# Self attention with scores and max products in 64-row tiles of the array, and value products of two key tiles together

### What is the reference?

```python
q = split_heads(holo_linear(x, basis_q, phase_q, amp_q))   # 2 x 16 heads x 1024 x 16
k = split_heads(holo_linear(x, basis_k, phase_k, amp_k))
v = split_heads(holo_linear(x, basis_v, phase_v, amp_v))
attn = jnp.einsum('bhqd,bhkd->bhqk', q, k) * scale
attn = jax.nn.softmax(attn, axis=-1)
out = jnp.einsum('bhqk,bhkd->bhqd', attn, v)
...
x = _layernorm(x + attention(x))
```

### What does the change do?

The stacks become four: `q_pairs` and `k_pairs` hold the four largest products of parts in 64 rows, `q_rest` and `k_rest` the two others and the max rows in 34. Each stands twice, in rows 0 to 63 and in rows 64 to 127. A score half is two matmuls into one bank, a max half one matmul over the 64 rows of pairs alone, and neighbours in the order lie in different row halves. The value products of two key tiles follow each other. The scores have three banks, shared with the two transposes; the turned outputs and max rows leave them by ScalarE, GpSimd does the final multiplication, and the max pass runs five key tiles ahead. The `probs` buffer moves into `G.AT`.

```diff
+STACK_A, STACK_B = 4 * DH, 2 * DH + 2
+ROW_B = 2 * DH
+TURN_UNITS = ["S00", "S01", "S10", "S11", "S20", "S21", "OUT", "S30", "S31", "S40", "S41", "MAX",
+              "S50", "S51", "S60", "S61", "S70", "S71"]
+def load_slot(sp, n, G, q_a, k_a, q_b, k_b, ready):
+    r = n.ring()
+    q = G.q_dram.rearrange("t b (h d) c -> t (b h) d c", d=DH)
+    k = G.k_dram.rearrange("t b (h d) c -> t (b h) d c", d=DH)
+    for half in range(2):
+        for t in range(2):
+            row = 64 * half + 32 * t
+            one = q[t:t + 1, n.times(1)]
+            sp.dma_start(q_a[row:row + 32, r, :], one.broadcast_to([2, DH, S])).then_inc(ready[r], 16)
+            sp.dma_start(k_a[row:row + 32, r, :], k[0:2, n.times(1)]).then_inc(ready[r], 16)
+        for row, qp, kp in ((64 * half, 0, 2), (64 * half + DH, 2, 0)):
+            sp.dma_start(q_b[row:row + DH, r, :], q[qp, n.times(1)]).then_inc(ready[r], 16)
+            sp.dma_start(k_b[row:row + DH, r, :], k[kp, n.times(1)]).then_inc(ready[r], 16)
+SLOT_LOADS = 16
...
-    ROWS = PROD + 2
-    HALF = NKT // 2
-    STEP_O, STEP_M = 2, 4
+    LEAD = 5
     with ExitStack() as st:
         sem, sb, psum = makers(nc, st, tag)
-        q_stack = sb("q_stack", [P, 4, S], BF16)
-        k_stack = sb("k_stack", [P, 4, S], BF16)
+        q_a, k_a = sb("q_pairs", [P, 4, S], BF16), sb("k_pairs", [P, 4, S], BF16)
+        q_b, k_b = sb("q_rest", [P, 4, S], BF16), sb("k_rest", [P, 4, S], BF16)
         values = sb("values", [P, 4, NKT, VW], F32)
-        probs = sb("probs", [P, EB, S], F32)
+        probs = G.AT[:].rearrange("p k (e s) -> p (k e) s", s=S)
         neg_max = sb("neg_max", [P, 4, TPB], F32)
-        max_rows = sb("max_rows", [TPB, 4, 2, P], BF16)
+        max_parts = sb("max_parts", [P, 4, 2, TPB], BF16)
+        max_rows = sb("max_rows", [2 * TPB, 4, P], BF16)
...
         pm = psum("ps_max", [P, 2, 2 * CH], F32)
-        pscore = psum("ps_score", [P, 2, CH], F32)
+        ring = psum("ps_ring", [P, 3, CH], F32)
         po = psum("ps_out", [P, CH], F32)
-        pmisc = psum("ps_misc", [P, CH], F32)
...
-            n, m = (s + 1, t + HALF) if t < HALF else (s + 2, t - HALF)
+            n, m = (s + 1, t + LEAD) if t < NKT - LEAD else (s + 2, t - (NKT - LEAD))
...
+        def bank(unit):
+            return TURN_UNITS.index(unit) % 3
+
+        def wait_bank(pe, s, unit):
+
+            at = TURN_UNITS.index(unit) - 3
+            owner = s + at // 18
+            before = TURN_UNITS[at % 18]
+            if before == "OUT" and owner.known() and owner.c == 0 or before == "MAX" and owner.known() and owner.c + 1 == SLOTS:
+                before = TURN_UNITS[at % 18 - 3]
+            if owner.known() and owner.c < 0:
+                return
+            if before == "OUT":
+                pe.wait_ge(out_copied, owner.times(1))
+            elif before == "MAX":
+                pe.wait_ge(row_done, owner.times(1, 2))
+            else:
+                pe.wait_ge(exp_done, owner.times(2 * NKT, 2 * int(before[1]) + int(before[2]) + 1))
+
         @block.sync
         def _(sp):
 
-            def rows(n):
+            def row(n):
 
                 r = n.ring()
                 sp.wait_ge(row_done, n.times(1, 1))
-                for part in range(2):
-                    sp.dma_start(q_stack[PROD + part:PROD + part + 1, r, :],
-                                 max_rows[:, r, part, :]).then_inc(rows_in[r], 16)
+                for half in range(2):
+                    row = 64 * half + ROW_B
+                    sp.dma_start(q_b[row:row + 2, r, :], max_rows[:, r, :]).then_inc(rows_in[r], 16)
+
+            def load(n):
+                load_slot(sp, n, G, q_a, k_a, q_b, k_b, ready)
 
             def slot(s):
                 if s.c + 1 < SLOTS or not s.known():
-                    rows(s + 1)
+                    row(s + 1)
                 if s.c + 4 < SLOTS or not s.known():
                     sp.wait_ge(pv_done, s.times(NKT, NKT))
                     load(s + 4)
 
-            def load(n):
-                r = n.ring()
-                load_queries(sp, n, q_stack[:, r, :], G.q_dram, ready[r])
-                load_keys(sp, n, k_stack[:, r, :], G.k_dram, ready[r])
-
-            for n in range(4):
+            for n in range(2):
                 load(Slot(0, n))
-            sp.wait_ge(rows_set, 1)
-            rows(Slot(0, 0))
+            row(Slot(0, 0))
+            for n in range(2, 4):
+                load(Slot(0, n))
...
+            def normalise(s):
+
+                par = s.ring(2)
+                pool.wait_ge(recip, s.times(1, 1))
+                dst = G.A[:, :, head_cols(s)].rearrange("p (j h) d -> p h j d", h=2)
+                inv = inv_sum[:, par].rearrange("p (h j o) -> p h j o", h=2, o=1).broadcast_to([P, 2, 4, DH])
+                pool.tensor_tensor(dst, out_t[:, par, :, 0:DH].rearrange("p (h j) d -> p h j d", h=2), inv,
+                                   ALU.mult).then_inc(filed, 1)
+
...
-            def max_unit(n, m):
-
-                r = n.ring()
+            def tile(half, stack, rows):
+                return stack[64 * half:64 * half + rows]
+
+            def keys(stack, n, a, z):
+                return stack[:, n.ring(), a:z]
+
+            def max_ready(n, m):
                 if m == 0:
-                    pe.wait_ge(ready[r], n.turn(32 * LOADS, 32 * LOADS))
+                    pe.wait_ge(ready[n.ring()], n.turn(16 * SLOT_LOADS, 16 * SLOT_LOADS))
                 wait(pe, max_done, pos(n, (NKT, m - 1)))
-                for h in range(2):
-                    mm = pe.matmul(pm[:, m % 2, h * CH:(h + 1) * CH], q_stack[0:PROD, r, m * P:(m + 1) * P],
-                                   k_stack[0:PROD, r, h * CH:(h + 1) * CH], start=True, stop=True)
-                mm.then_inc(max_made, 1)
-
-            def max_turn(n, index):
-
-                pe.wait_ge(max_done, n.times(NKT, NKT))
-                if index is not None:
-                    pe.wait_ge(misc_done, index)
-                pe.transpose(pmisc[0:TPB, 0:P], neg_max[:, n.ring(), :], G.ident[:]).then_inc(misc_made, 1)
-
-            def score(s, t, h):
-
-                r = s.ring()
-                g = 2 * t + h
-                if g == 0:
-                    pe.wait_ge(rows_in[r], s.turn(32, 32))
-                wait(pe, exp_done, pos(s, (2 * NKT, g - 1)))
-                pe.matmul(pscore[:, h, :], k_stack[0:ROWS, r, t * P:(t + 1) * P], q_stack[0:ROWS, r, h * CH:(h + 1) * CH],
-                          start=True, stop=True).then_inc(score_made, 1)
+
+            def max_half(n, m, h):
+                return pe.matmul(pm[:, m % 2, h * CH:(h + 1) * CH], tile(h, keys(q_a, n, m * P, (m + 1) * P), STACK_A),
+                                 tile(h, keys(k_a, n, h * CH, (h + 1) * CH), STACK_A), start=True, stop=True)
+
+            def pairs(s, t, h):
+                pe.matmul(ring[:, bank(f"S{t}{h}"), :], tile(h, keys(k_a, s, t * P, (t + 1) * P), STACK_A),
+                          tile(h, keys(q_a, s, h * CH, (h + 1) * CH), STACK_A), start=True, stop=False)
+
+            def remainder(s, t, h):
+                pe.matmul(ring[:, bank(f"S{t}{h}"), :], tile(h, keys(k_b, s, t * P, (t + 1) * P), STACK_B),
+                          tile(h, keys(q_b, s, h * CH, (h + 1) * CH), STACK_B),
+                          start=False, stop=True).then_inc(score_made, 1)
+
+            def scores(s, t):
+
+                more = ahead_of(s, t)
+                if t == 0:
+                    pe.wait_ge(rows_in[s.ring()], s.turn(32, 32))
+                wait_bank(pe, s, f"S{t}0")
+                pairs(s, t, 0)
+                if more:
+                    max_ready(*more)
+                    max_half(*more, 1).then_inc(max_made, 1)
+                remainder(s, t, 0)
+                wait_bank(pe, s, f"S{t}1")
+                pairs(s, t, 1)
+                if more:
+                    max_half(*more, 0).then_inc(max_made, 1)
+                remainder(s, t, 1)
+
+            def max_turn(n):
+
+                pe.wait_ge(part_done, n.times(1, 1))
+                pe.transpose(ring[0:2 * TPB, 2, 0:P // 2].bitcast(BF16), max_parts[:, n.ring()].rearrange("p a t -> p (a t)"),
+                             ident_b[:]).then_inc(max_turned, 1)
 
...
+            def slot(s):
+                known = s.known()
+                for t in range(NKT):
+                    scores(s, t)
+                    if t == 0 and not (known and s.c == 0):
+                        pv(s + -1, NKT - 2)
+                        pv(s + -1, NKT - 1)
+                    if t == 2 and not (known and s.c == 0):
+                        out_turn(s + -1)
+                    if t >= 2 and t % 2 == 0:
+                        pv(s, t - 2)
+                        pv(s, t - 1)
+                    if t == 4 and (not known or s.c + 1 < SLOTS):
+                        wait_bank(pe, s, "MAX")
+                        max_turn(s + 1)
+
...
+            def copy_out(s):
 ```

(154 more changed lines are left out.)

6 lines of the change are left out of this document (3 added, 3 removed).

### Where does the old version spend its time?

How to read it: one execution, slowest core, us unless ns; L and a number is a source line. 1 busy time by engine, 2 the same in 40 slices (tenths; PEclk the granted TensorE clock), 3 DMA queues, 4 the chain that set the end, 5 groups by cost and what they waited for, 6 DMA issues and landing times. The chain is left out here.

```text
span 1649.7 us, 25567 instructions
## 1 busy us (share of the span) xinstructions
PE 1338.3 (81%) x7901; PEld 758.5 (46%) x7901; DVE 1063.1 (64%) x2109; ACT 876.5 (53%) x1483; POOL 209.5 (13%) x353
## 2 busy tenths in 40 slices
PE   5689999999996557779989999979515668874885
PEld 1223333333334223558878888864214323343663
DVE  5578888888865457653347575745989557744547
ACT  3346777777775246566566767635612336543232
POOL 0000000000000011010020202004651010022400
PEclk9579999999998779979999999989857769996887
DMA  8301000100000421113234444400000331104001
GB/s 297 114 20 37 31 29 29 35 32 29 30 10 1 127 72 66 39 65 102 72 120 141 140 140 140 140 27 1 0 0 1 96 80 53 47 14 151 1 0 64
DMA packets 72151, 106.92 MB, mean 65 GB/s; under 512 B 19337, under 2 KB 45322, under 8 KB 71570
## 3 DMA queue, kind: packets, MB, share of 16 engines
q1 hardware_dynamic: 71698, 105.03, 19.7%
q0 software_dynamic: 384, 1.05, 0.2%
HBM read 87.53 MB, written 18.25 MB: 64 GB/s over the span
## 5 line engine op out<-in xcount | busy, mean ns | idle before, releaser
L641 DVE TENSOR_REDUCE a_neg_max<-a_ps_max 128x1 f32<-128x1024 f32 x256 | 310.2, 1223 | 73.0 <-PE a_ps_max L544 63.3
L623 ACT ACTIVATE a_probs<-a_ps_score 128x512 f32<-128x512 f32 x512 | 277.8, 594 | 144.1 <-PE a_ps_score L562 143.7
L1545 PE MATMUL f_ps_h<-f_h_hi,f_w_hi 128*128 128x512 f32 x640 | 252.3, 394 | 8.3 <-DVE f_w_lo L1536 4.4
L1545 PE MATMUL f_ps_h<-f_h_lo,f_w_hi 128*128 128x512 f32 x640 | 250.6, 392 | 0.0
L544 PE MATMUL a_ps_max<-a_k_stack,a_q_stack 96*128 96x512 bf16 x512 | 159.4, 394 | 11.2 <-DMA a_k_stack<-k_parts 9.4
L573 PE MATMUL a_ps_out<-a_probs,a_values 128*32 128x256 f32 x2048 | 164.3, 393 | 0.4 <-ACT a_probs L623 0.4
L562 PE MATMUL a_ps_score<-a_q_stack,a_k_stack 98*128 98x512 bf16 x512 | 156.6, 385 | 4.3 <-DMA a_q_stack<-a_max_rows 4.1
L1536 DVE TENSOR_TENSOR f_w_lo<-w_raw,f_w_hi 128x1024 fp32r<-128x1024 f32 (+1 forms) x96 | 111.7, 1166 | 51.3 <-ACT f_w_hi L1531 51.2
L1545 PEld LDWEIGHTS f_ps_h<-f_h_hi,f_w_hi 128*128 128x128 f32 x640 | 121.2, 189 | 37.8 <-DVE f_w_lo L1536 4.8
L1545 PEld LDWEIGHTS f_ps_h<-f_h_lo,f_w_hi 128*128 128x128 f32 x640 | 121.3, 190 | 24.7
L1752 DVE TENSOR_TENSOR f_h_lo<-f_h_full,f_h_hi 128x512 fp32r<-128x512 f32 x64 | 44.2, 691 | 88.4 <-ACT f_h_hi L1668 87.8
(11 more groups left out here) (337 smaller groups left out, 2226.8 us busy)
## 6 DMA issues: line engine op xcount, KB each, us to landing
w_raw<-in_ffn_units SPq DMA_DIRECT2D x80, 512.0 KB, 3.3
qx_parts<-p_split_parts SPq DMA_DIRECT2D x32, 192.0 KB, 2.3
w_raw<-in_ffn_w SPq DMA_DIRECT2D x16, 256.0 KB, 2.6
wmat<-in_wmat SPq DMA_DIRECT2D x1, 3584.0 KB, 15.0
q_parts<-ps_split_parts SPq DMA_DIRECT2D x8, 384.0 KB
k_parts<-ps_split_parts SPq DMA_DIRECT2D x8, 384.0 KB, 2.7
a_q_stack<-q_parts SPq DMA_DIRECT2D x32, 96.0 KB
a_k_stack<-k_parts SPq DMA_DIRECT2D x32, 96.0 KB
```

Source lines behind the costliest of these rows:

```text
L623: act.activation(probs[:, e, h * CH:(h + 1) * CH], pscore[:, h, :], ACT.Exp).then_inc(exp_done, 1)
L641: dve.tensor_reduce(neg_max[:, n.ring(), m:m + 1], pm[:, m % 2, :], AX_X, ALU.max, negate=True).then_inc(max_done, 1)
L1545: mm = pe.matmul(out, w[:, slot, wcols], x, start=(first and n == 0), stop=(last and n == len(pairs) - 1))
```

### What were the times without the change?

| What | Value |
|---|---|
| time, median of 3 runs | 1653.85 us (1650.75 to 1656.09) |
| profiled execution, span | 1649.7 us |
| first to last score matmul of this stage (L562) | 92.1 to 495.5 us |
| busy in each 50 us from 100 to 450 us: PE | 50.0 us, clock granted 1.00 |
| the same: DVE | 41.3 to 42.2 us |
| the same: ACT | 35.1 to 35.6 us |
| DVE TENSOR_REDUCE of the maximum (L641), x256 | mean 1223 ns |
| ACT exponential of 128x512 (L623), x512 | mean 594 ns, two in a row take 1.08 us |

### What did the forecast say?

The prediction took a closed chain through SyncE's queue to bound the kernel: 2.1 + 10.2 + 2.5 = 14.8 us a head. 28 heads add 62 us, the start 7, the last three give back 5: 1717 us, range 1675 to 1765.

### What happened to the run time?

New time over old: 1.1121, so slower.

The changed kernel takes 1840.01 us (median of 4 runs, 1838.9 to 1846.92) where the kernel before took 1654.97 in the same series: the ratio is 1.1121, with a 95% interval from 1.1083 to 1.1159. It is slower, as forecast, but by 185 us where 63 were forecast, and far outside the range.

What follows compares the result with a forecast made beforehand.

Steps and rivals of the forecast that it cites:

- the direction: Whole kernel: slower with chance 0.87, same 0.03, faster 0.10; about 64 us were to be added.
- the ring: Self attention: loads wait for the previous head's last value product, max rows queue behind them on SyncE; 14.8 us a head.
- middle term: SyncE, each head: issuing 16 loads in place of 6, eight of 32 rows and eight of 16, takes 10.2 us.
- the three loads of a stack: SyncE in the kernel before: three loads issued one after the other in 2.14 us, the first 0.34, the last 0.80.
- Its reading by rows: SyncE's issue time read as following load size: 0.34 us for 16 rows, 0.71 us for 32.
- The landing of the max rows: End of each head's chain: from the issue of the next head's max rows to the first score, 2.5 us.
- The start of the ring: Each head: loads start when the previous head's last value product is done, about 2.1 us into the head.
- the lower clock: Case above the range: TensorE waits 4 us a head and is granted its lower clock.
- The pace of the engines: Self attention: TensorE, VectorE and ScalarE need about 10 us a head each; alone, this would give heads of 10.8 us.
- The sum: Self attention: 28 heads at 14.8 instead of 12.6 us add 62 us; about 64 us in all.
- The stage's begin: Between heads 0 and 1, loads of heads 2 and 3 stand ahead of the max rows: 7 us more.
- The three last heads: End of the self attention: the three last heads give back 5 us.

### Why the forecast had the direction and the ring, but a third of the size

**The main cause.** The loads of each head grew from 6 to 16 and from 384 to 768 KB. SyncE needs 9.8 to 10.3 us to issue them, and the DMA moves their bytes for 12.3 us. The stores of the next head's max rows stand behind them in SyncE's program, and land only when these bytes have moved; the loads of the next head start only when a value product that waits for those rows is done. That closed ring sets a head at 18.8 us where TensorE had set it at 12.7. With the loads of 28 heads taken out the changed kernel took 1648.8 us instead of 1840.0, and 1702.7 us with all of them in place and only the row stores moved between their halves.

**That a ring through SyncE's queue, and not an engine, would set the pace: right.** The size of its middle term was right too: 10.2 us for 16 loads, worked out from the shortest and the median issue in the trace before (0.34 and 0.71 us), measured 9.8 to 10.3. (The forecast has the three loads of a stack in the wrong order: the trace has them at 0.80, 0.71 and 0.36 us, for 48, 32 and 16 rows. Its reading by rows stands.) But the forecast took this issue for what sets the length between its start and its landing. In the trace the bytes of the loads move for longer, 12.3 us from 1.5 us after the first issue on, and in each of the 28 heads the rows land at the end of that: the score that waits for them starts 14.8 to 15.7 us after the first issue, no later where SyncE needed 10.3 us than where it needed 9.8. The forecast had no term for the moving of the bytes. Halving the bytes alone gave back 90 us; no run shortened the issue alone, so what it would give by itself is not shown.

**The landing of the max rows, as the forecast put it "from their issue to the first score it takes 2.5 us": mis-sized, the largest step of the miss.** It measured 4.5 to 5.5 us, 5.2 on average. The 2.5 was read at the stage's first score, where the last load had been issued at 81.1 us, 8.5 us before the stores. In the ring the stores follow 768 KB of loads (eight of 64 and eight of 32), and the bytes still move: 48 GB/s in the 5 us in which TensorE waits. With half the bytes in equally many loads the landing fell back to 2.6 us, and the kernel took 1749.6 us. Issuing the stores from ScalarE did not evade it (1759.3 us): they went out 1.6 us before the last load was issued, and landed 3.6 us after it. With half of the loads on GpSimd's queue the kernel took 1698.0 us; there both the issue on SyncE and the moving of the bytes (8.8 us in the head that was looked at) were shorter.

**The start of the ring, "about 2.1 us into a head": mis-sized.** It measured 3.7 us in every head, since TensorE comes out of its wait of 5 us with a granted clock of 0.50. With that wait filled by matmuls whose results are not used it measured 2.13 us, and the kernel took 1807.0 us, 33 less. The forecast had the lower clock as what lies above its range; it should have been in the sum, because the ring it forecast held a wait of 4 us in every head.

**The pace of the engines, "heads of 10.8 us": wrong, too low.** Without the loads of the later heads a head takes 11.9 us. The tiles in 64 rows do run side by side, two matmuls start together every 0.22 us, but the forecast added up each engine's work and left out who waits for whom. Three score banks and the value products of two key tiles in a row make TensorE and ScalarE wait for each other: two key tiles take 2.91 us, in which ScalarE works 2.1 and VectorE 2.4. That this comes from the banks and the pairing is read from the trace; neither was undone by itself. It costs the change most of its gain, 0.6 us a head instead of 1.8, though in the changed kernel the ring hides it.

**The sum.** Forecast were 2.1 + 10.2 + 2.5 = 14.8 us a head; measured are 3.7 + 10.0 + 5.2 = 18.8 on average (rounded terms). 28 heads at 18.8 instead of 12.7 us add 171 us. The stage's begin adds 14.9 instead of the forecast 7, and not by the forecast's way: the second head's max rows were ready 1.4 us after the loads ahead of them had been issued, and what cost time were a first score 3.5 us later, a wait of 5.7 us of the max products for the third head's loads, and 3.4 us for the max rows to land. The three last heads were forecast to give back 5 us and take 1.7 more than before. That is 187.6 of 187.7 us. Two terms of a ring that repeats 28 times were each read in a place where the ring didn't run.

### What carries over to other kernels?

When a change multiplies the DMAs of a loop, add up the issue time of the queue and also the time in which the bytes move, at the rate that the DMA shows for such loads (49 GB/s here for much of the time), and look for what small, urgent transfer stands behind them in the same program; where the bulk loads wait for the work that the urgent one opens, the two form a ring, and its length is the pace. Put the urgent store between the loads (137 us here, for an edit of a few lines), not on another issuer alone (81 us), since the bytes share the way. And price each term of such a ring under the ring's own conditions: the landing with the loads' bytes in flight, the engine's work at the clock that it has after the ring's own wait.

### What did the runs show of the hardware?

- The issue of a load on SyncE followed its rows, not its bytes: 0.63 to 0.69 us for 32 rows and 0.32 to 0.38 for 16 in the heads of the ring, the same with 2 KB and with 1 KB a row. "DMA: Bandwidth & Descriptors" of the Trainium skill, section Issuing engines are not separate DMA queues, says that the time a sequencer takes to initiate a DMA is usually small relative to the DMA itself. Here it was not small: 16 issues took 9.8 us, and their bytes 12.3 us to move.
- For much of a head the loads moved with a DMA share of 0.13, 2 of 16 engines, at 49 to 50 GB/s. A low share says nothing of how long a small transfer waits: two stores of 4 KB landed 1.3 us after their issue behind 384 KB of loads, and 3.2 to 4.2 us after it behind 768 KB.
- TensorE's granted clock was 0.50 for the 3.3 us that followed a wait of 5 us, and 1.00 when matmuls whose results are not used filled 4.5 us of the same wait. Filling it made the kernel 33 us faster.
- GpSimd issued its loads in 0.5 to 0.6 us each beside SyncE. With the loads on two queues the bytes of a head moved in 8.8 us at 89 GB/s instead of 12.3 us.
